# Minus mean times rstd of both normalizations on POOL in place of DVE

**Trace summary.** The page is one execution under the profiler, slowest core; times in us unless marked ns, Lnnn a source line. Parts: engine busy times, 40 slices in busy tenths (PEclk is TensorE's granted clock), DMA queues, the critical chain, the costliest instruction groups (busy, mean ns, idle before and its releaser), DMA issues.

```text
span 973.6 us, 16706 instructions
## 1 busy us (share of the span) xinstructions
PE 923.7 (95%) x5824; PEld 790.2 (81%) x5824; DVE 807.8 (83%) x2200; ACT 738.8 (76%) x1441; POOL 424.4 (44%) x319
## 2 busy tenths in 40 slices
PE   2699999999999999999999999999999999999984
PEld 1367879798898979889797988989798887989873
DVE  5768887988989799898979989897998878697953
ACT  3558977978797887869788786978878787687842
POOL 1008380836346172633617263371725528082821
PEclk9999999999999999999999999999999999999996
DMA  7220001020110202011020201102020000000001
GB/s 243 101 73 1 23 32 35 1 86 2 45 44 14 74 1 79 9 44 44 9 80 1 73 16 44 44 5 84 1 66 23 1 23 1 23 1 23 2 22 44
DMA packets 28676, 37.38 MB, mean 38 GB/s; under 512 B 944, under 2 KB 20016, under 8 KB 28592
## 3 DMA queue, kind: packets, MB, share of 16 engines
q1 hardware_dynamic: 28592, 36.31, 11.4%
HBM read 27.92 MB, written 8.39 MB: 37 GB/s over the span
## 4 chain that ended last, share of the span: by engine, by line
PE 88%; DVE 5%; issue 3%; ACT 2%; DMA 1%; POOL 0%; SPq 0%; POOLq 0%; ACTq 0%; DVEq 0%
PE bank L313 23%; PE bank L235 12%; PE bank L276 11%; PE bank L198 11%; PE bank L349 11%; PE bank L338 10%; PE bank L249 6%; PE bank L325 3%; DVE junk L1621 2%; PE bank L218 1%; PE bank L260 1%; DMA x_t<-in_x_dram 1%; ACT attn L1045 1%; ACT xs L1054 1%; DVE logit L1633 0%
## 5 line engine op out<-in xcount | busy, mean ns | idle before, releaser
L828 POOL TENSOR_TENSOR logit<-logit,mask 128x1024 f32<-128x1024 f32 x160 | 340.7, 2145 | 132.9 <-ACT logit L1091 132.9
L313 PEld LDWEIGHTS bank<-xl,logit 128*128 128x128 f32 x2048 | 244.9, 192 | 11.4 <-issue 5.1
L313 PE MATMUL bank<-xl,logit 128*128 128x129 f32 x2048 | 249.5, 275 | 1.5 <-ACT logit L1111 1.1
L1091 ACT ACTIVATE logit<-bank,xl 128x512 f32<-128x512 f32 x320 | 198.1, 700 | 43.1 <-PE bank L198 43.1
L1621 DVE CUSTOM_DVE_ANT_0 junk<-bank,mask_T 128x512 bf16<-128x512 f32 x320 | 200.9, 683 | 2.9 <-PE bank L198 2.5
L1633 DVE TENSOR_TENSOR logit<-logit,bank 128x1024 f32<-128x1024 f32 x160 | 191.5, 1209 | 10.1 <-PE bank L198 8.8
L235 PE MATMUL bank<-attn,xs 128*128 128x512 f32 x256 | 119.5, 611 | 14.9 <-ACT xs L1054 14.5
L276 PE MATMUL bank<-w_t,x1T 128*128 128x258 f32 (+1 forms) x512 | 133.6, 386 | 0.0
L349 PE MATMUL bank<-xl,logit 128*128 128x257 f32 x512 | 124.2, 387 | 4.5 <-ACT logit L1111 4.5
L338 PE MATMUL bank<-w_t,hid_T 128*128 128x259 f32 x512 | 122.1, 382 | 0.2 <-DVE hid_T L1655 0.2
L349 PEld LDWEIGHTS bank<-xl,logit 128*128 128x128 f32 x512 | 96.0, 195 | 17.1 <-ACT logit L1111 4.8
(11 more groups left out here) (80 smaller groups left out, 1253.0 us busy)
## 6 DMA issues: line engine op xcount, KB each, us to landing
adj_t<-in_adj_dram SPq DMA_DIRECT2D x16, 1024.0 KB, 5.1
x_t<-in_x_dram SPq DMA_DIRECT2D x16, 512.0 KB, 3.8
out_dram<-out_t SPq DMA_DIRECT2D x16, 512.0 KB, 2.9
w_t<-in_L_gnn_W_dram SPq DMA_DIRECT2D x3, 256.0 KB, 6.2
w_t<-in_L_gnn_W_dram SPq DMA_DIRECT2D x1, 512.0 KB, 5.9
hid_T<-in_L_gnn_a_dram SPq DMA_DIRECT2D x1, 256.0 KB, 5.8
hid_T<-in_L_gnn_att_src_dram SPq DMA_DIRECT2D x1, 256.0 KB, 6.3
hid_T<-in_L_gnn_att_dst_dram SPq DMA_DIRECT2D x1, 256.0 KB, 6.4
```

The costliest lines, as they stand in the source:

```text
L313: last = nc.tensor.matmul(u.bank[:, j * D1:(j + 1) * D1], logit[n][:, k, q * P:(q + 1) * P], xl1[g % 2][:, k, n * D1:(n + 1) * D1], start= ...
L828: nc.gpsimd.tensor_tensor(logit[n][:, b, :], logit[n][:, b, :], mask[g % 4][:, b, :], ALU.add).then_inc(masked_ready[layer], 1)
L1091: last = nc.scalar.activation(logit[n][:, b, :], u.bank[:], ACT.Prelu, bias=a_col(g, n, b), alpha=SLOPE)
```

**Starting point.**

- time, median of 3 runs: 975.26 us (974.59 to 975.45)
- the profiled execution: its time, its span: 975.32 us, 973.6 us
- busy: PE (TensorE): 923.7 us, 95%
- busy: DVE: 807.8 us, 83%
- busy: ACT (ScalarE): 738.8 us, 76%
- busy: POOL: 424.4 us, 44%
- chain that ended last, by engine: PE 88%, DVE 5%, issue 3%, ACT 2%
- POOL power, L842 and L848: 16 each, mean 1.07 us

**Reference program.**

```python
def _layernorm(x, axis=-1, eps=1e-05):
    m = jnp.mean(x, axis=axis, keepdims=True)
    v = jnp.var(x, axis=axis, keepdims=True)
    return (x - m) / jnp.sqrt(v + eps)
...
x = _layernorm(x + _L0_gnn_ref(x, L0_gnn_W, L0_gnn_a, adj), axis=-1)        # one attention layer
x = _layernorm(x + _L1_gnn_ref(adj, x, W1, att_src1, att_dst1, b1,          # 4 heads of 128, elu,
                               W2, att_src2, att_dst2, b2), axis=-1)        # then one head of 256
```

**Change tried.** The product is computed on POOL directly behind the power, in two multiplies: minus one times the mean into a new tile, and that times rstd. POOL waits between them for its own results. The two DVE functions and all their calls are gone. One more constant tile is filled at the start. The order of everything else is as it was.

```diff
+        minus_one = sb("minus_one", [P, NB])
+        neg_mean = sb("neg_mean", [P, NB])
+        neg_mean2 = sb("neg_mean2", [P, NB])
-        POOL_CONSTS, THROUGH1, THROUGH2 = 11, 2 * KF * H, 2 * KH
+        POOL_CONSTS, THROUGH1, THROUGH2 = 12, 2 * KF * H, 2 * KH
...
             def rstd_1(g):
                 pool.wait_ge(var_ready, nth(1, g, 0))
                 nc.gpsimd.tensor_tensor(rstd[:], var_eps[:], minus_half[:], ALU.pow).then_inc(rstd_ready, 1)
+                nc.gpsimd.tensor_tensor(neg_mean[:], moments[:, :, 0], minus_one[:], ALU.mult).then_inc(rstd_ready, 1)
+                pool.wait_ge(rstd_ready, nth(2, g, 1))
+                nc.gpsimd.tensor_tensor(nmr[:], neg_mean[:], rstd[:], ALU.mult).then_inc(nmr_ready, 1)
...
             def rstd_2(g):
                 pool.wait_ge(var2_ready, nth(1, g, 0))
                 nc.gpsimd.tensor_tensor(rstd2[:], var_eps2[:], minus_half[:], ALU.pow).then_inc(rstd2_ready, 1)
+                nc.gpsimd.tensor_tensor(neg_mean2[:], moments2[:, :, 0], minus_one[:], ALU.mult).then_inc(rstd2_ready, 1)
+                pool.wait_ge(rstd2_ready, nth(2, g, 1))
+                nc.gpsimd.tensor_tensor(nmr2[:], neg_mean2[:], rstd2[:], ALU.mult).then_inc(nmr2_ready, 1)
...
+            const(nc.gpsimd.memset(minus_one[:], -1.0))
...
-            def center(g):
-                dve.wait_ge(rstd_ready, nth(1, g, 0))
-                nc.vector.scalar_tensor_tensor(out=nmr[:], in0=moments[:, :, 0], scalar=-1.0, in1=rstd[:],
-                                               op0=ALU.mult, op1=ALU.mult).then_inc(nmr_ready, 1)
...
-            def center2(g):
-                dve.wait_ge(rstd2_ready, nth(1, g, 0))
-                nc.vector.scalar_tensor_tensor(out=nmr2[:], in0=moments2[:, :, 0], scalar=-1.0, in1=rstd2[:],
-                                               op0=ALU.mult, op1=ALU.mult).then_inc(nmr2_ready, 1)
...
                 denominators2(t - 6, 3)
-                center(t - 3)
                 summed2(t - 6, 3)
...
                 denominators(t - 4, 2, 1)
-                center2(t - 6)
                 xl1_out(t - 3, 1, 1)
```

More of the change, by code:

```diff
@@ L1577, in spreads @@
                 nc.vector.tensor_scalar(var_eps[:], moments[:, :, 1], EPS, None, ALU.add).then_inc(var_ready, 1)
-            def center(g):
-                if not live(g):
-                    return
-                dve.wait_ge(rstd_ready, nth(1, g, 0))
-                nc.vector.scalar_tensor_tensor(out=nmr[:], in0=moments[:, :, 0], scalar=-1.0, in1=rstd[:],
-                                               op0=ALU.mult, op1=ALU.mult).then_inc(nmr_ready, 1)
             def x1_cols(g):
@@ L1740, in opening @@
                 rden_0(1)
-                center(0)
                 mask_T_high(2)
@@ L1757, in opening @@
                 xl1_out(0, 2, 1)
-                center(1)
                 rden_0(2)
@@ L1803, in opening @@
                 hid_cols(0, 3)
-                center(2)
                 maxima(1, 1)
@@ L1912, in closing @@
                 denominators(11, 3, 1)
-                center(13)
                 denominators2(10, 0)
@@ L1960, in closing @@
                 xl1_out(13, 0, 1)
-                center2(10)
                 xl1_out(13, 1, 0)
@@ L1991, in closing @@
                 maxima(13, 1)
-                center(14)
                 maxima(13, 2)
@@ L2010, in closing @@
                 xl1_out(14, 0, 0)
-                center2(11)
                 xl1_out(14, 0, 1)
@@ L2046, in closing @@
                 summed2(12, 3)
-                center(15)
                 shifted(14, 0, 0)
@@ L2077, in closing @@
                 xl1_out(15, 2, 0)
-                center2(12)
                 xl1_out(15, 2, 1)
@@ L2123, in closing @@
                 denominators(15, 3, 1)
-                center2(13)
                 elu(15, 1)
@@ L2143, in closing @@
                 shifted(15, LAST, 1)
-                center2(14)
                 denominators2(15, 0)
@@ L2153, in closing @@
                 spreads2(15)
-                center2(15)
             opening()
```

**Forecast.** TensorE was taken to set the pace in the middle, leaving gains only in filling and draining. 975.26 - 0.5 (at 857.7) - 0.3 (at 68.9) + 0.3 (the end) gave about 974.8 us, range 973.4 to 976.0.

**Effect.** The edit hardly moved the run time (-0.20%).

| | before | after |
|---|---|---|
| median (range), 17 runs each | 974.62 us (973.94 to 975.91) | 972.85 us (971.49 to 974.61) |
| ratio, 95% interval | | 0.9980 (0.9973 to 0.9988) |
| the profiled execution: its time, its span | 975.32 us, 973.6 us | 972.50 us, 970.8 us |
| busy: PE, DVE, POOL | 923.7, 807.8, 424.4 us | 921.5, 794.6, 436.2 us |

The account below looks back on a forecast made before the run.

Parts of the forecast that it names:

- The middle of the run does not move: In the ten repeated steps TensorE sets the pace, so DVE's shorter stream and POOL's extra operations should not move it.
- At 68.9 I counted 0.3 us: Filling, first normalization: product about 0.7 us sooner, 0.3 us counted since only part of TensorE's gaps hangs on it.
- That these were all the places: Filling and draining: gains counted only at the slow DVE multiplies at 68.9 and 857.7, together about 0.8 us.
- At 857.7: Last graph's first normalization: product some ten microseconds earlier on POOL, ending TensorE's 0.53 us wait at 861.6; 0.5 us saved.
- The end costs 0.3 us: Last chain, power to normalization: two POOL multiplies replace one 0.16 us DVE multiply behind a hop, 0.3 us more.
- The slower way: POOL's extra operations delay the last graphs' masks and share DVE's port badly: 0.2 us per last ten powers, 977.3 us; slower 0.06.
- The case given 0.80: Whole kernel: the time stays the same, chance 0.80, beside 0.14 for faster and 0.06 for slower.

**Why the prediction was wrong.**

**The main cause.** The DVE multiply of the first normalization, four columns with two inputs from SBUF, stood until POOL's running instruction was through: 0.16 us of work took 1.10, 0.88 and 1.73 us at the three places where something hung on it, graphs 1, 2 and 15. Taking it off DVE gave 0.69, 0.59 and 0.64 us there. With only this product moved the kernel took 972.91 us beside 974.74 before; with it left on DVE, in four multiplies of one column with one SBUF tensor input each, 0.57 us for the four, 972.72 us. So it is the wait for POOL, and not DVE's or POOL's share of the work. The Trainium skill, "SBUF — State Buffer", section "Who interferes with whom", tells of this lock between DVE instructions with two SBUF inputs and GpSimd instructions that read SBUF; these two runs agree with it.

**The middle of the run does not move: right.** From 218 to 799 us the kernel after is ahead by 1.39 to 1.44 us throughout, with TensorE busy for 100 of 100 us.

**At 68.9 I counted 0.3 us, as a share of the 0.7 by which the product comes sooner: the term was mis-sized.** All 0.69 us came through. The product releases the normalization, which stands on ScalarE in front of the scaling of the next graph, for whose result TensorE waits; nothing on that chain had slack. (The chain of waits shows this; no run parts the early product from DVE's saved time at this place.)

**That these were all the places: wrong, and this is the step that failed most.** I summed two slow multiplies and left out the third, 0.88 us at 116.75, though the chain of waits before ran over it (0.80 us). It was worth 0.59 us: eight microseconds of DVE's work stood behind it, and TensorE waited for the end of that. With the product on POOL and the DVE multiply kept as dead work, 0.89 us again, this place gained nothing.

**At 857.7 the size was near (0.5 us, measured 0.64), and the reason wrong.** I put it down to the product being there early, which would end TensorE's wait of 0.53 us at 861.6. That wait did go, but it is not what decides. With the early product and the DVE multiply kept as dead work, ScalarE normalized early and 0.42 us was ahead for a while, but TensorE then waited at 869.97 for DVE, and 0.03 us was left; that kernel took 973.62 us. With the product at its old place on DVE, but in the four multiplies, 0.57 us in place of 1.73, this place gained 0.65 us. The gain thus hangs on what DVE loses in the multiply, most of the 1.7 us. That 0.5 us came near the measured size is in part luck.

**The end costs 0.3 us: right.** It costs 0.25 us (1.49 us from power to normalization, before 1.24). With only the second product moved the kernel gained nothing, 975.33 us beside 974.74.

**The slower way did not happen.** POOL's extra work, 12 us in all, delayed no work of TensorE in the repeated steps, and none of its 64 multiplies took more than 0.21 us.

In sum I had 0.3 + 0.5 - 0.3, 0.5 us faster; the traces show 0.69 + 0.59 + 0.64 - 0.25, 1.67, and 1.77 was measured, of which a part can be the clock in the last product. The time, 972.85 us, lies 0.55 below the range. Part of that is the base: I counted from 975.26 us, the median of 3 runs, and the median of 17 is 974.62; 1.77 below 975.26 would be 973.49, just inside the range. The gain itself was still more than three times what I forecast. The case given 0.80, the same time, holds only as far as 0.2% counts as the same: the interval of the ratio, 0.9973 to 0.9988, leaves no change out.

**What to carry to other kernels.**

Look for small instructions whose duration changes from place to place: here a DVE instruction of four columns took 0.16 us in one row and 0.9 or 1.7 in another, and the difference was a wait inside the instruction, which stands in its duration and not in the idle time before the next one. Compare its end with that of POOL's instruction beside it. Then either move it to where nothing hangs on it, or give it another form and look at its duration again (one column at a time with one SBUF tensor input worked here; one input alone did not free a `tensor_scalar` of four columns), and count its worth at every place where the chain of waits runs over it, those behind which a long stretch of one engine's work follows among them.

**What the runs showed of the hardware.**

- A DVE multiply of 128x4 with two SBUF inputs takes 0.16 us alone and ends together with POOL's running addition or mask work otherwise, in up to 1.74 us. Four `tensor_scalar` of 128x1 with a pointer scalar take 0.56 to 0.58 us together beside the same work of POOL. A `tensor_scalar` of 128x4 with one tensor input and a constant takes 0.17 us alone, and 0.90 and 0.88 us beside two of POOL's additions (823.36 and 949.55).
- It goes the other way too: in the kernel before, POOL's power at 926.13, begun while a DVE `scalar_tensor_tensor` of 128x1024 with two SBUF inputs ran (925.96 to 927.18), took 1.92 us, and the one at 105.79, beside another such (105.70 to 106.90), 1.99; the median is 1.01 to 1.02.
- The same 32 matmuls at the end took 8.66 to 10.18 us in six profiled executions, as the clock had fallen to 0.50 in the idle time before them and came back at different moments. That alone is nearly as much as the change.
